# Logits moved behind the next item's parts, an earlier turn, and group zero's stacks loaded between two writes

**Profiler page.** One profiled execution on the slowest core, in us unless ns is written; L12 is line 12 of the kernel. 1 busy time (PEld: TensorE's weight loads), 2 busy tenths in 40 slices (PEclk: granted clock), 3 DMA queues, 4 the chain that ended last, 5 costly groups with the idle time before them and its releaser, 6 DMA issues.

```text
span 1311.9 us, 29904 instructions
## 1 busy us (share of the span) xinstructions
PE 1141.6 (87%) x9450; PEld 964.3 (74%) x9450; DVE 861.0 (66%) x2475; ACT 603.7 (46%) x1196; POOL 245.0 (19%) x218
## 2 busy tenths in 40 slices
PE   4699999898989898664499999999999999999961
PEld 3455566565656565543499999999999999999961
DVE  6465567676767767655566766757575767657556
ACT  5477776666666755441222423333232424233216
POOL 4111111122131311233111121112111111112110
PEclk8799999899999998996699999999999999999995
DMA  8687668788786868835714215151414233141144
GB/s 272 167 199 182 155 165 199 160 196 205 173 214 147 218 149 199 233 116 171 252 27 107 49 32 128 32 128 30 122 25 103 56 81 80 32 128 28 31 131 152
DMA packets 106190, 173.03 MB, mean 132 GB/s; under 512 B 9968, under 2 KB 74224, under 8 KB 102000
## 3 DMA queue, kind: packets, MB, share of 16 engines
q1 hardware_dynamic: 90416, 148.66, 43.1%
q0 software_dynamic: 13440, 17.97, 8.0%
q10 hardware_dynamic: 2240, 5.26, 1.0%
HBM read 112.69 MB, written 59.16 MB: 131 GB/s over the span
## 4 chain that ended last, share of the span: by engine, by line
PE 40%; DVE 6%; issue 3%; ACT 1%; DVEq 1%; DMA 0%; ACTq 0%; SPq 0%
PE HB L1418 26%; PE YB L1428 13%; DVE lo L1551 2%; PE XB L1401 1%; DVE prod L1596 1%; DVE hh L1598 1%; DVE lh L1600 1%; ACT hi L1465 1%; DVE got L1615 1%; DVE cst L1623 1%; ACT got L1523 0%; DVEq L1302 0%; DMA xg<-xs 0%; DVE cmv L1627 0%; DVE lx L1565 0%
## 5 line engine op out<-in xcount | busy, mean ns | idle before, releaser
L1418 PE MATMUL HB<-hx,hi 128*128 128x256 f32 x1152 | 326.3, 283 | 1.5 <-DVE lx L1565 1.5
L1418 PE MATMUL HB<-lx,hi 128*128 128x256 f32 x1152 | 322.6, 280 | 0.0
L1418 PE MATMUL HB<-hx,lo 128*128 128x256 f32 x1152 | 322.6, 280 | 0.0
L850 ACT ACTIVATE probs<-SC 128x1024 f32<-128x1024 f32 (+2 forms) x288 | 252.0, 904 | 145.1 <-PE SC L636 87.5
L1504 ACT ACTIVATE gate_s<-HB 128x256 f32<-128x256 f32 x288 | 107.9, 382 | 346.7 <-PE HB L1418 336.5
L1596 DVE TENSOR_TENSOR prod<-gate_s,HB 128x256 f32<-128x256 f32 x288 | 120.8, 420 | 155.5 <-ACT gate_s L1504 109.9
L1418 PEld LDWEIGHTS HB<-hx,hi 128*128 128x128 f32 x1152 | 219.2, 190 | 1.9 <-DVE lo L1551 1.9
L1418 PEld LDWEIGHTS HB<-lx,hi 128*128 128x128 f32 x1152 | 217.7, 189 | 0.0
L1418 PEld LDWEIGHTS HB<-hx,lo 128*128 128x128 f32 x1152 | 217.5, 189 | 0.0
L1380 POOL DMA_INDIRECT ys<-ysb,dest_u x72 | 114.9, 1595 | 542.7 <-ACT ysb L1488 516.1
L1428 PE MATMUL YB<-hi,hh 128*128 128x256 f32 x576 | 163.2, 283 | 13.8 <-issue 10.3
(11 more groups left out here) (162 smaller groups left out, 1623.3 us busy)
## 6 DMA issues: line engine op xcount, KB each, us to landing
QS<-q_stack SPq DMA_DIRECT2D x64, 512.0 KB, 10.4
KS<-k_stack SPq DMA_DIRECT2D x64, 384.0 KB, 8.7
raw<-in_w SPq DMA_DIRECT2D x96, 256.0 KB, 3.4
q_stack<-hl_q SPq DMA_DIRECT2D x64, 256.0 KB
xg<-xs SPq DMA_DIRECT2D x38, 260.0 KB, 2.8
k_stack<-hl_k SPq DMA_DIRECT2D x32, 256.0 KB
ys<-pads SPq DMA_DIRECT2D x1, 4352.0 KB, 18.0
Hs<-in_x SPq DMA_DIRECT2D x8, 512.0 KB, 9.8
```

What stands on the lines that cost most here:

```text
L850: return nc.scalar.activation(spread(probs[:, 0, at:at + 1], dst), spread(SC[c % 2][:, 512 * bank:512 * bank + 1], src), ACT.Exp, scale=SCALE)
L1418: last = mm(out, w[:, a, c], x[:, s, a, :], start=(a == 0 and p == 0), stop=(a == DH - 1 and p == 2))
```

**Starting point.**

- median of three runs: 1315.55 us (1314.71 to 1316.81)
- the profiled execution's own time: 1315.16 us
- its span: 1311.9 us
- TensorE matmuls busy: 1141.6 us, 87%
- VectorE busy: 861.0 us, 66%
- ScalarE busy: 603.7 us, 46%
- granted TensorE clock, mean: 0.943
- attention, up to about 600 us: busy TensorE 44 to 48 us of each 50 us from 100 to 500 us

**Reference program.**

```python
def attention(x):                       # 16 heads of 16, 4 key/value heads
    x = x + global_latent_attn(rmsnorm(x, norm1_w), ...)   # causal
    x = x + local_gqa_attn(rmsnorm(x, norm2_w), ...)       # causal, window of 64
    return x                            # each: project, rope, qk_norm, softmax(q k^T / 4) v, wo
x = x + layernorm(attention(layernorm(x)))
xs = layernorm(x)
logits = xs @ gate_w                    # 8 experts, the best 2 of each token
out[t] = sum over its two experts e of w[t, e] * ((silu(xs @ w1[e]) * (xs @ w3[e])) @ w2[e])
x = x + layernorm(out)
```

**Patch.** In the long halves the turn of x is placed at step 6 and its copy at step 7, each one step earlier. For the first four tails the logits go from the last step of the long half to step 0 of the following short half, where they stand behind that half's first two parts in TensorE's order, and the picks go from step 0 to step 1. Where a global item follows a local one, the stacks of group zero are loaded after the first query part's writes and before the second's; before, they were loaded after all writes.

```diff
--- before.py
+++ after.py
@@ -98,7 +98,7 @@
 
 
 PARTS = (2, 0, 1)
-WIDE = dict(norm=(1, 3, 4, 6), parts=(1, 2, 4), split=(2, 3, 5), out=(4, 6), turn=7, turned=8,
+WIDE = dict(norm=(1, 3, 4, 6), parts=(1, 2, 4), split=(2, 3, 5), out=(4, 6), turn=6, turned=7,
             project=(9, 11, 13, 15), rope=(10, 12, 14, 16), qk=(18, 19), x=15)
 NARROW = dict(norm=(2, 4, 2, 4), parts=(0, 0, 1), split=(1, 1, 2), turn=2, turned=3,
               project=(4, 5, 6, 7), rope=(5, 6, 7, 8), out=(9, 10), qk=(10, 10), x=-1)
@@ -124,7 +124,7 @@
 
     k, n = 2 * b + 5, 2 * b + 6
     at = [(k, 0), (k, 7), (k, 8), (k, 9), (k, 10), (k, 12), (k, 13), (k, 14), (k, 14), (k, 15), (k, 17), (k, 17),
-          (k, 18), (k, 18), (k, 19), (n, 0), (n + 1, 1), (n + 1, 3)]
+          (k, 18), (k, 18), (n, 0), (n, 1), (n + 1, 1), (n + 1, 3)]
     if b == 3:
         at[16:] = [(n + 1, 8), (n + 1, 9)]
     if b > 3:
@@ -500,6 +500,8 @@
                         sp.wait_ge(q_stacked[g], 16 * (k - 1))
                 for i in range(len(PARTS)):
                     restack_part(k, i)
+                    if i == 1 and ITEMS[k][0] == 0 and k > 1 and ITEMS[k - 1][0] == 1:
+                        load_stacks(k, 0)
 
             def load_stacks(k, g):
 
@@ -545,7 +547,8 @@
                         load_x(XLOADS[k])
                     if 0 <= k < NK - 1:
                         for g in range(KVH - 1):
-                            if s == max(CPG[ITEMS[k][0]] * (g + 1) + 1, at["split"][2]):
+                            early = g == 0 and ITEMS[k][0] == 1 and ITEMS[k + 1][0] == 0
+                            if s == max(CPG[ITEMS[k][0]] * (g + 1) + 1, at["split"][2]) and not early:
                                 load_stacks(k + 1, g)
                     for b in tails_at("store", k, s):
                         sp.wait_ge(x1_ready, b + 1)
```

**Predicted.** TensorE was taken to set the pace where long and short halves alternate; two thirds of four waits (5.7, 4.3, 3.3, 6.9; 20.2 us), some 13.5 us, would be won, giving 1,302 us, range 1,295 to 1,309.

**After the run.** New time over old: 0.9879, so faster.

| kernel | median, us | lowest to highest | ratio to before, 95% interval |
|---|---|---|---|
| before | 1315.53 | 1314.71 to 1316.81 | |
| changed | 1300.53 | 1298.25 to 1306.15 | 0.9879, 0.9856 to 0.9901 |
| changed, measured again on another occasion | 1298.32 | 1297.94 to 1300.20 | 0.9852, 0.9818 to 0.9887 |

The account below looks back on a forecast made before the run.

Parts of the forecast that it names:

- The waits for the logits' reader (5.7 us) and for FT (4.3 us) go: Alternating stretch: second query part waits 5.7 us for the logits' bank, logits 4.3 us for ScalarE's FT copy; both winnable.
- it would be read by then: Third part takes the key part's bank, which VectorE should have read, since the logits' 2.68 us lie between.
- The parts come earlier, and the scores' 6.9 us go with it: Start of long halves: parts, stack writes and group zero's load come about 3.7 us earlier, removing the first scores' 6.9 us.
- The early load adds a little: Loading group zero's stacks between the two query parts' writes adds a little to the parts' earlier start; no size given.
- the slow path that I had named: Queue waits for first query part's landing; group two's stacks late; net loss about 4.5 us at four transitions, some 1,333 us.
- The turn at step six saves 3.3 us: Long halves: turning a step earlier gives the xT copy another step, against a projection's 3.3 us wait for xT.
- The sum: two thirds of 20.2 us of waits, 13.5 us: Alternating stretch: four touched waits total 20.2 us; two thirds won, the rest partly returning as waits for ScalarE's exponentials.
- TensorE's work was called unchanged: TensorE's own work stays the same, so part of the gain returns as waits for ScalarE's exponentials.

**Why the forecast of the time was right, and some of its steps were not.**

The main cause of the 15 us, from 1315.5 to 1300.5, is the logits' new place behind the next item's first two parts. With that edit alone the kernel took 1297.9 us (ratio 0.9865, 0.9832 to 0.9899); with the turn's edit alone 1317.2 us (1.0018, 0.9996 to 1.0039); with everything but the early load of group zero's stacks 1298.4 us (0.9861), against 1300.5 us with all (0.9879).

- *The waits for the logits' reader (5.7 us) and for FT (4.3 us) go.* Right: both are gone from TensorE's waits. The third part now waits for VectorE's read of the key part's bank instead, 1.5 us in four waits, where I had said it would be read by then.
- *The parts come earlier, and the scores' 6.9 us go with it.* Right, and enough by itself: with the logits moved alone, no score waits for stacks.
- *The early load adds a little.* Wrong. With it the scores wait 2.6 us for QS in one trace and 0.8 in another, and without it not at all. The first group's load must wait for the first query part to land in any case; holding the second part's writes behind it only delays the next group. It is a small form of the slow path that I had named, with a net loss of 4.5 us at each transition and for group two; it hit group one, by 1.1 us at most. By the times alone the early load is neither a gain nor a loss that could be told.
- *The turn at step six saves 3.3 us.* Wrong. The wait for xT goes, but with the turn moved alone 1.4 us for the norm and 0.9 us for the exponentials stand there instead, and no time is saved.
- *The sum: two thirds of 20.2 us of waits, 13.5 us.* The total was near, in part by luck, as errors cancelled. This is the step that failed: TensorE's work was called unchanged, and it is unchanged in count but not in time. In the part where long and short halves alternate, net of what came back, mainly behind ScalarE's exponentials, the waits gave 10 us, half of 20.2. The remainder there came with TensorE's clock: busy time fell by 8.5 us in one pair of traces (278.9 to 270.4) and by 3.6 us in another (275.8 to 272.2), for the same products. With the last two items of attention added, where the changed kernel's clock was lower in both pairs, the split is another: idle time fell by 12.4 and 12.0 us, busy time by only 1.7 and 2.1. So over attention as a whole the idle time that went is near the 13.5 us, and the last two items took back part of what the clock gave before them.

The clock can be followed in the traces. With the logits at the end of the long half, TensorE stood 1.06 us for FT, computed logits of eight columns, and during these or right behind them the granted clock went to 1.2 instead of 2.4 GHz for 3 to 7 us. That was so behind 12 of 12 logits in three traces with the old order. With only that stop filled by useless products, it was so behind 0 of 4, and the kernel took 1306.3 us (0.9925, 0.9902 to 0.9948) while the other waits of the alternating part stayed. In its trace part of that gain, 6.4 us against one trace of before, stands in the experts, so the 9.7 us are not all shown to be the clock's. With the logits moved it fell behind 8 of 16 in four traces, each time for the shorter stay (a mean of 0.83 over ten microseconds). So the logits' new place does not keep the clock up for certain. They are as thin as before and follow other products directly, but a stop of 0.65 to 0.68 us for the exponentials stands about 2.4 us ahead of them, and one of 0.38 us behind them, in all 16 places. Why the clock falls behind some and not behind others is open. The Trainium skill, "TensorE: Matmul & The Clock Gate", section "A second HAM failure mode: psum-queue depth-cycling", tells of a kernel that stops often and briefly between groups of products and whose clock goes down and up again. The traces here agree in that a short stop, 1.06 us, was followed by such a fall and rise; but here it was one stop in each place, with thin products behind it.

The first pair of traces also shows 5.0 us given back in the last two items of attention (62.5 to 67.5 us). A second trace of the kernel before has 67.6 us there as well, so it need not belong to the change. It is not shown that none of it does: three traces with the logits in their old place have 62.5, 63.3 and 67.6 us there, four with them moved 63.8, 67.5, 68.2 and 68.3.

**What to carry to other kernels.**

Before adding up TensorE's waits, look at the granted clock behind each of them: a short stop that is followed by products at half the clock can cost more than its own length, and filling the stop with useless products is a way to test it. Then add up the stretches behind it too, as a lower clock there can take part of the gain back. In an in-order queue with shared banks, move what waits for another engine behind work that is ready, above all if that work starts a long chain through other engines and DRAM. And test the parts of a change one by one: here one edit of three held the gain.

**What the runs showed of the hardware.**

- More TensorE work made the kernel faster: five products of 1.25 us in all, in place of a 1.06 us stop, four times, took 9.7 us off 1316.0. The median of the runs' mean granted clock went from 0.939 to 0.945.
- The same program's traces differ in where the clock falls: the same two items took 62.5 us at a mean clock of 0.95 in one execution and 67.6 us at 0.85 in another, with the whole times at 1315.2 and 1313.8 us. A difference of some microseconds in a single pair of traces may be no more than that.
